# Expert output biases kept one per partition and picked by a block of ones, and the second layer norm's statistics moved into the attention stage

## The edit

The biases `b2` now lie one expert per partition, in a tile of their own (`b2_in`, 16 partitions x 256). `b2_r` holds their high parts on partitions 0 to 15 and the low parts on 32 to 47. The expert is picked by the stationary operand: `pick_r[u]`, a 128 x 128 block with ones in rows `e` and `32 + e`, which ScalarE writes once per expert. The high cast leaves `prepare` and stands in turn 16 of attention. Since `b2_in` no longer borrows the space of two expert weights, all four first weights are loaded without waiting for `prepare`.

The statistics of the second layer norm are taken on VectorE in attention turn `i` for pair `i - 5`, between `a_xn` and the wait for the softmax's exponentials; GpSimd makes the factor and the offset with a power and stores them for all 32 sequences. Attention has one more turn on account of this (lag 5). Cross keeps only the third layer norm's statistics, and ScalarE writes `x_q` ahead of the router's exponentials and of `x_hl` instead of after them.

```diff
@@ constants
+    for e in range(EXPERTS):
+        c[[e, 32 + e], C_PICK + e] = 1.0
@@ joined
     attention.peeled(PAIRS + 3)
+    attention.peeled(PAIRS + 4)
     cross.head(begin=2)
@@ loads
-            sp.dma_start(b2_in, b2.rearrange("(a e) d -> a e d", a=1)).then_inc(ld_b2.sem, 16)
-            for e in range(2):
+            sp.dma_start(b2_in[:], b2).then_inc(ld_b2.sem, 16)
+            for e in range(4):
                 load_w(sp, e, e)
             sp.wait_ge(setup.sem, setup.at(0))
-            for e in (2, 3):
-                load_w(sp, e, e)
@@ GpSimd, attention
+                if on(5):
+                    pool.wait_ge(q_stats.sem, q_stats.at(i - 5))
+                    pool.tensor_tensor(q_var[:], q_mv[:, :, 1], eps[:, 0:2], ALU.add)
+                    pool.tensor_tensor(q_neg[:], q_mv[:, :, 0], minus[:], ALU.mult)
+                    pool.drain()
+                    pool.tensor_tensor(q_rs[:], q_var[:], half[:, 0:2], ALU.pow)
+                    pool.drain()
+                    pool.tensor_tensor(q_rstd[:, bass.ds(2 * (i - 5), 2)], q_rs[:], plus[:], ALU.mult)
+                    pool.tensor_tensor(q_mr[:, bass.ds(2 * (i - 5), 2)], q_neg[:], q_rs[:], ALU.mult
+                                       ).then_inc(q_norm.sem, 1)
@@ VectorE, attention
+                if on(5) and has(i - 6):
+                    dve.wait_ge(q_norm.sem, q_norm.at(i - 6))
                 if on(1):
                     dve.wait_ge(a_norm.sem, a_norm.at(i - 1))
...
+                if on(5):
+                    dve.drain()
+                    for b in range(2):
+                        dve.bn_stats(q_stat[:, b], res[:, bass.ds(2 * (i - 5) + b, 1), :].rearrange("p a d -> p (a d)")
+                                     ).then_inc(q_stats.sem, 1)
+                    dve.drain()
+                    for b in range(2):
+                        dve.bn_aggr(q_mv[:, b], q_stat[:, b]).then_inc(q_stats.sem, 1)
@@ VectorE, prepare
-                for half_ in range(2):
-                    at = slice(half_ * EXPERTS // 2, (half_ + 1) * EXPERTS // 2)
-                    dve.tensor_tensor(b2_r[32:33, at], b2_in[:, at], b2_r[0:1, at].bitcast(F32), ALU.subtract)
+                dve.tensor_tensor(b2_r[32:32 + EXPERTS], b2_in[:], b2_r[0:EXPERTS].bitcast(F32), ALU.subtract)
@@ VectorE, cross
-                if on(0):
-                    dve.bn_stats(n_stat[:, 0], seq(i))
                 if on(4):
-                    dve.bn_stats(n_stat[:, 1], seq(i - 4))
+                    dve.bn_stats(n_stat[:], seq(i - 4))
...
-                if on(0):
-                    dve.bn_aggr(n_mv[:, 0], n_stat[:, 0])
@@ ScalarE, attention
+                if isinstance(i, int) and i == PAIRS:
+                    act.wait_ge(cleared.sem, cleared.at(0))
+                    act.wait_ge(ld_b2.sem, ld_b2.at(0))
+                    act.copy(b2_r[0:EXPERTS], b2_in[:]).then_inc(b2_hi.sem, 1)
@@ ScalarE, prepare
-                act.wait_ge(ld_b2.sem, ld_b2.at(0))
-                act.copy(b2_r[0:1], b2_in).then_inc(b2_hi.sem, 1)
                 act.wait_ge(setup.sem, setup.at(0))
@@ ScalarE, cross
+                if on(0):
+                    if isinstance(i, int) and i < 3:
+                        act.wait_ge(q_norm.sem, q_norm.at(0 if i < 2 else PAIRS - 1))
+                    if has(i - 1):
+                        act.wait_ge(q_t.sem, q_t.at(i - 1))
+                    act.activation(x_q[:], seq(i), ACT.Identity, bias=q_mr[:, bass.ds(i, 1)],
+                                   scale=q_rstd[:, bass.ds(i, 1)]).then_inc(ln2_q.sem, 1)
                 if on(5):
                     act.wait_ge(pick4.sem, pick4.at(i - 5))
...
-                if on(0):
-                    act.wait_ge(mean_r.sem, mean_r.at(i))
-                    if has(i - 1):
-                        act.wait_ge(q_t.sem, q_t.at(i - 1))
-                    act.activation(x_q[:], seq(i), ACT.Identity, bias=n_mr[:, 0:1], scale=n_rstd[:, 0:1]
-                                   ).then_inc(ln2_q.sem, 1)
@@ ScalarE, experts
+            def biases(e, u):
+
+                act.copy(e_b1[:, u], b1_sb[:, bass.ds(e, 1)].rearrange("p a m -> p (a m)")).then_inc(b1_s.sem, 1)
+                act.copy(pick_r[u][:], picks[:, bass.ds(e, 1)].to_broadcast([P, P])).then_inc(b1_s.sem, 1)
@@ TensorE, experts
                     if m == 0:
-                        pe.matmul(ps_y[k], ones_r[:], b2_r[:, bass.ds(e, 1)].rearrange("p a d -> p (a d)"),
-                                  start=False, stop=False)
+                        pe.matmul(ps_y[k], pick_r[u][:], b2_r[:], start=False, stop=False)
```

More of the change, by code:

```diff
@@ L55 @@
 PAIRS = SEQS // 2
-NORMS = 2 + X_HEADS
+NORMS = 1 + X_HEADS
 GROUPS = X_DH + 1
@@ L64 @@
 C_SEL = C_THR + EXPERTS * TOKENS // ROWS
-C_END = C_SEL + 2 * X_HEADS
+C_PICK = C_SEL + 2 * X_HEADS
+C_END = C_PICK + EXPERTS
 HL_ROWS = 104
@@ L174, in decoder_layer @@
         centre = cst[:, C_CENTRE:C_CENTRE + P]
+        picks = cst[:, C_PICK:C_END]
         iota16 = cst[:, C_IOTA:C_IOTA + EXPERTS]
@@ L197, in decoder_layer @@
         rw = sb("rw", [P, CH, EXPERTS])
-        b2_r = sb("b2_r", [P, EXPERTS, DIM], F32R)
+        b2_in = sb("b2_in", [EXPERTS, DIM])
+        b2_r = sb("b2_r", [P, DIM], F32R)
+        pick_r = [sb(f"pick_r{u}", [P, P], F32R) for u in range(4)]
         ones_r = sb("ones_r", [P, P], F32R)
@@ L238, in decoder_layer @@
         a_res = step("a_res")
-        n_stat = sb("n_stat", [P, 2, 6])
-        n_mv = sb("n_mv", [P, 2, 2])
+        n_stat = sb("n_stat", [P, 6])
+        n_mv = sb("n_mv", [P, 2])
+        q_stat = sb("q_stat", [P, 2, 6])
+        q_mv = sb("q_mv", [P, 2, 2])
+        q_var = sb("q_var", [P, 2])
+        q_rs = sb("q_rs", [P, 2])
+        q_neg = sb("q_neg", [P, 2])
+        q_rstd = sb("q_rstd", [P, SEQS])
+        q_mr = sb("q_mr", [P, SEQS])
+        minus = sb("minus", [P, 2])
+        plus = sb("plus", [P, 2])
         n_var = sb("n_var", [P, X_HEADS])
@@ L248, in decoder_layer @@
         n_ln = sb("n_ln", [P, NORMS])
-        n_mr = sb("n_mr", [P, 2])
+        n_mr = sb("n_mr", [P, 1])
         x_q = sb("x_q", [P, DIM])
@@ L315, in decoder_layer @@
         warm = step("warm", 2)
+        q_stats = step("q_stats", 4)
+        q_norm = step("q_norm")
         variances = step("variances")
@@ L366, in decoder_layer @@
         w_in = sb("w_in", [P, 4, WN])
-        b2_in = w_in[0:1, 2:4, :].rearrange("p a (e d) -> p (a e) d", d=DIM)
         attention_memory = ExitStack()
@@ L424, in decoder_layer @@
         b2_hi = step("b2_hi")
-        b1_s = step("b1_s")
+        b1_s = step("b1_s", 2)
         w_hi_s = step("w_hi_s", 4)
@@ L580, in _ @@
             pool.memset(eps[:], EPS).then_inc(cst_ready.sem, 1)
+            pool.memset(minus[:], -1.0)
+            pool.memset(plus[:], 1.0)
+            pool.drain()
             pool.wait_ge(cst_ready.sem, cst_ready.at(0))
@@ L598, in attention @@
                     pool.memset(gw_t[:], 0.0).then_inc(cleared.sem, 1)
-            Stage(pool, PAIRS, 4, 2, attention).run()
+            Stage(pool, PAIRS, 5, 2, attention).run()
             pool.wait_ge(setup.sem, setup.at(0))
@@ L826, in cross @@
                 slot = (w + 3) % 4
-                norms = on(0) or on(4)
+                if on(4):
+                    dve.wait_ge(rsqrt.sem, rsqrt.at(i - 4))
                 if on(3):
@@ L832, in cross @@
                     dve.tensor_reduce(h_ss[:], h_sq[:], AX.X, ALU.add)
-                if norms and has(i - 1):
-                    dve.wait_ge(rsqrt.sem, rsqrt.at(i - 1))
-                if on(0):
-                    dve.bn_stats(n_stat[:, 0], seq(i))
                 if on(4):
-                    dve.bn_stats(n_stat[:, 1], seq(i - 4))
-                if norms:
+                    dve.bn_stats(n_stat[:], seq(i - 4))
+                if on(3) or on(4):
                     dve.drain()
-                if on(0):
-                    dve.bn_aggr(n_mv[:, 0], n_stat[:, 0])
                 if on(4):
-                    dve.bn_aggr(n_mv[:, 1], n_stat[:, 1])
+                    dve.bn_aggr(n_mv[:], n_stat[:])
                 if on(3):
@@ L847, in cross @@
                     dve.tensor_tensor(n_var[:], h_e2[:], h_ss[:], ALU.add)
-                if norms or on(3):
+                if on(3) or on(4):
                     dve.drain().then_inc(variances.sem, 1)
@@ L892, in cross @@
                                              ALU.add, ALU.add).then_inc(a_read.sem, 1)
[L893 to L896, removed]
+                if on(4):
+                    dve.wait_ge(rsqrt.sem, rsqrt.at(i - 3))
                     if on(5):
                         dve.wait_ge(ln3_x.sem, ln3_x.at(i - 5))
-                    dve.scalar_tensor_tensor(n_mr[:], n_mv[:, :, 0], -1.0, n_rstd[:, 0:2], ALU.mult, ALU.mult
+                    dve.scalar_tensor_tensor(n_mr[:], n_mv[:, 0:1], -1.0, n_rstd[:, 0:1], ALU.mult, ALU.mult
                                              ).then_inc(mean_r.sem, 1)
                 if on(3):
```

(53 more changed lines are left out.)

## The program it belongs to

```python
x = x + attention(layernorm(x))                 # 16 heads, softmax over the head's 16 columns
x = x + cross(layernorm(x), ctx, ctx)           # 8 heads, decays from a cumulative sum of gates
h = layernorm(x)
top4 of softmax(h @ router_w + router_b), renormalised to weights c[token, expert]
x = x + sum over e of (gelu(h @ w1[e] + b1[e]) @ w2[e] + b2[e]) * c[:, e]
```

## The kernel as it stood

| what | value |
|---|---|
| median of 3 runs | 997.18 us (996.88 to 997.81) |
| profiled execution, its own time | 1001.62 us |
| span of that execution | 999.8 us |
| mean granted TensorE clock | 0.954 of full speed |
| PE busy | 910.4 us (91%) |
| DVE busy | 654.9 us (65%) |
| ACT busy | 603.4 us (60%) |
| POOL busy | 450.7 us (45%) |
| PE busy, 25 to 120 us (attention) | 93.36 of 95 us |
| PE busy, 230 to 300 us (cross) | 67.22 of 70 us |

### Profiler output for the unedited kernel

How to read it: one execution, slowest core, us unless ns; L and a number is a source line. 1 busy time by engine, 2 the same in 40 slices (tenths; PEclk the granted TensorE clock), 3 DMA queues, 4 the chain that set the end, 5 groups by cost and what they waited for, 6 DMA issues and landing times.

```text
span 999.8 us, 26378 instructions
## 1 busy us (share of the span) xinstructions
PE 910.4 (91%) x7066; PEld 860.0 (86%) x7068; DVE 654.9 (65%) x2029; ACT 603.4 (60%) x1725; POOL 450.7 (45%) x590
## 2 busy tenths in 40 slices
PE   9999957999999999994688899979999999899995
PEld 6899947989889888882578899979999999899995
DVE  7877744788888888886255565555556565475553
ACT  4555544677766767774356566656666666475662
POOL 3211100055455555557134456554665646455665
PEclk9999978999999999995789999999999999999998
DMA  6400030133333333322676655654565655545554
GB/s 199 132 0 0 1 115 18 47 111 113 113 102 107 109 110 105 110 92 99 185 170 134 157 81 89 141 124 73 85 140 88 150 116 88 108 80 90 88 89 56
DMA packets 114707, 100.34 MB, mean 100 GB/s; under 512 B 31138, under 2 KB 106018, under 8 KB 114658
## 3 DMA queue, kind: packets, MB, share of 16 engines
q1 hardware_dynamic: 87682, 61.76, 22.0%
q0 software_dynamic: 26976, 38.03, 20.5%
HBM read 52.82 MB, written 46.92 MB: 100 GB/s over the span
## 4 chain that ended last, share of the span: by engine, by line
DMA 21%; PE 19%; issue 5%; DVE 4%; POOL 4%; DVEq 1%; SPq 1%; POOLq 1%; ACT 1%; ACTq 0%
DMA out_rows<-e_y,e_idx 19%; PE psum L1252 16%; DVE e_y L976 2%; DMA xt_rows<-routed_rows 2%; PE psum L1448 2%; POOL routed_rows L619 1%; POOL tick L631 1%; POOL out_rows L632 1%; PE psum L1474 1%; SPq L450 1%; DVE e_idx L975 0%; DVEq L975 0%; DVEq L450 0%; DMA routed_rows<-pay,r_dst 0%; ACT e_xh L1182 0%
## 5 line engine op out<-in xcount | busy, mean ns | idle before, releaser
L632 POOL DMA_INDIRECT out_rows<-e_y,e_idx x144 | 236.5, 1642 | 53.3 <-issue 48.6
L1252 PE MATMUL psum<-e_xh,w_parts 128*128 (+1 forms) x1152 | 246.9, 287 | 11.7 <-issue 7.6
L1252 PE MATMUL psum<-w_parts,e_hh 128*128 128x256 f32 x1152 | 229.5, 289 | 3.0 <-DVE e_hl L968 2.8
L1189 ACT ACTIVATE e_h<-psum,e_b 128x256 f32<-128x256 f32 x288 | 134.8, 474 | 160.7 <-PE psum L1252 128.7
L1252 PEld LDWEIGHTS psum<-e_xh,w_parts 128*128 128x128 f32 x1152 | 197.0, 193 | 14.0 <-issue 13.8
L1252 PEld LDWEIGHTS psum<-w_parts,e_hh 128*128 128x128 f32 x1152 | 178.5, 191 | 6.3 <-DVE e_hl L968 5.1
L1252 PE MATMUL psum<-e_xl,w_parts 128*128 (+1 forms) x576 | 164.8, 286 | 0.0
L1252 PE MATMUL psum<-w_parts,e_hl 128*128 128x256 f32 x576 | 162.9, 283 | 0.0
L619 POOL DMA_INDIRECT routed_rows<-pay,r_dst x128 | 126.9, 991 | 45.2 <-issue 44.6
L631 POOL TENSOR_TENSOR tick<-half 1x1 f32 (+1 forms) x144 | 47.1, 327 | 194.2 <-DVE e_y L976 147.5
L962 DVE TENSOR_TENSOR e_xl<-psum,e_xh 128x512 f32 (+1 forms) x73 | 50.4, 691 | 112.5 <-ACT e_xh L1182 108.1
(11 more groups left out here) (206 smaller groups left out, 1866.7 us busy)
## 6 DMA issues: line engine op xcount, KB each, us to landing
xt_rows<-routed_rows SPq DMA_DIRECT2D x73, 256.0 KB
w_in<-w SPq DMA_DIRECT2D x32, 512.0 KB, 5.1
routed_rows<-pad SPq DMA_DIRECT2D x16, 288.0 KB, 2.7
res<-x SPq DMA_DIRECT2D x16, 256.0 KB, 2.9
c_t<-ctx_t SPq DMA_DIRECT2D x32, 128.0 KB, 2.2
c_x<-ctx_t SPq DMA_DIRECT2D x128, 32.0 KB
out_rows<-res SPq DMA_DIRECT2D x32, 128.0 KB
xt_meta<-routed_rows SPq DMA_DIRECT2D x73, 32.0 KB
```

The source lines that it names most:

```text
L632: pool.indirect_dma_start(out, bass.IndirectOffsetOnAxis(ap=e_idx[k][:], axis=0), e_y[k][:], None, compute_op=ALU.add).then_inc(added[k].s ...
L1189: act.activation(e_h[:, m], ps_hid[m], ACT.Gelu, bias=e_b1[:, u, m:m + 1]).then_inc(hidden_s[m].sem, 1)
L1252: mm = pe.matmul(out_, a, b, start=(first and n == 0), stop=(last and n == len(todo) - 1))
```

## A guess before measuring

The prediction took the bias path to set the junction's end and TensorE to limit cross and attention. Its terms, -7.5 - 2.5 - 6 - 1 + 1 = -16 us, gave 981 us, range 973 to 989 us.

## On the chip

The edit saved 1.2% of the run time.

| | before | after |
|---|---|---|
| first comparison, medians | 997.18 us (996.88 to 997.81, 3 runs) | 986.53 us (982.67 to 987.05, 3 runs) |
| ratio, 95% interval | | 0.988 (0.984 to 0.992) |
| profiled execution, its own time | 1001.62 us | 986.53 us |
| span of that execution | 999.8 us | 984.8 us |
| PE / DVE / ACT / POOL busy | 910.4 / 654.9 / 603.4 / 450.7 us | 901.9 / 650.1 / 600.5 / 472.1 us |

The account below looks back on a forecast made before the run.

Parts of the forecast that it names:

- The prediction's 7.5 us for this gap: Junction: both bias instructions shrink to roughly 0.4 us each and the cast is issued earlier, 7.5 us off TensorE's idle time.
- 2.5 us for a clock that stays up behind a gap of 2 to 3 us: Behind the junction's gap: TensorE's clock should stay up instead of running at 1.2 GHz, worth another 2.5 us.
- 1 us for the first cross turns: Start of the cross stage: the first turns should save about 1 us more.
- the step that failed: Cross, TensorE nearly always busy: the wait for `x_q`, 0.3 us each, goes; ceiling 9.6 us over 32 sequences, 6 us taken.
- VectorE's lighter queue: Cross: VectorE loses a 418 ns statistic a turn; named beside `x_q`'s earlier place, without a term of its own.
- 1 us of loss: Attention: VectorE gains about 1.2 us of work a pair where it waited 1.06 us; TensorE is the limit, 1 us charged in all.
- 0 predicted: Experts: the block of ones is a short copy on a ScalarE with slack, the bias matmul keeps its size: 0.

## Looking back

### Why the prediction was right in time, and wrong in some of its steps

The forecast was 981 us (973 to 989), 16 us faster. Measured were 986.5 us in one comparison and 981.4 us in a longer one, both inside the range. By the moment when the expert stage begins the trace has 16.0 us, the very sum that was forecast, but that is partly luck: cross with its end gave 2.1 us less than its term, and the junction 0.6 us and attention 1.5 us more than theirs. The junction is here the time from the 14th cast `a_z2hi` of attention to the first `pay` of cross.

**The main cause: the biases' casts left the path between attention and cross.** Sixteen rows of biases on one partition cost 3.60 us of ScalarE and then 4.48 us of VectorE while TensorE stood idle for 10.04 us; on 16 partitions they cost 0.40 and 0.41 us, and the idle time was 2.76 us. With the bias part alone in the kernel before, the junction took 10.5 us less and the expert stage began 10.8 us earlier, of the 16.0 us that the whole change gives by that point. (By the medians it took 982.9 us against 996.5, as much as the whole change gained; those runs do not resolve what the statistics part adds to it.) The prediction's 7.5 us for this gap measured 7.3 us, which is what the two instructions lost in duration. The cost goes by the elements of one partition: 2,048 of them took 2.24 us on VectorE (4.48 us for two), 256 took 0.41 us. The Trainium skill, in "VectorE: DVE Perf Modes", section "First, the fixed hardware budget", describes the datapath as one lane for each of the 128 partitions; by that, 15 more partitions cost nothing, and these rows agree. Of the 10.5 us about 2 are left when the gap and the clock (an estimate, below) are taken off. Whether the earlier loads of two experts' weights had a share in them was not tried apart.

**The clock behind the gap.** Predicted were 2.5 us for a clock that stays up behind a gap of 2 to 3 us, and 1 us for the first cross turns. The junction as a whole was predicted to gain 11 us and gained 11.6 (61.76 to 50.19), but its terms were off. Behind the gap TensorE worked at 1.2 GHz for 5.8 us before, from the end of the gap at 136.5 us to 142.3 us, and for 3.4 us after (granted clock 0.58 from 130 to 134 us). At half speed the difference is worth about 1.2 us, an estimate from these stretches, and not 2.5. Six profiled kernels of this study have the gap of 2.76 us: in four of them the clock fell behind it, in two it stayed up, as the prediction had it for all. The statistics part alone, which leaves the gap at 10.03 us, took 3.5 us off the junction where the prediction had 1 us; what in it did so is not taken apart.

How long the junction takes goes with the clock. The whole change took 50.2 us there at a mean clock of 0.90, 47.8 us at 0.96 in another execution of the same kernel, and 47.5 us at 1.00 with the removed statistic put back as unused work, though that kernel had more to do. So some 2.7 us of the junction depend on where the clock falls, which differs between two executions of one program. The Trainium skill, "TensorE: Matmul & The Clock Gate", section "What's actually happening", says that the gate knows two levels only, and that its watch on the engine's activity does not start anew with the kernel. The stretches agree with the first: they show 0.50, 1.00, and values between only where a change can fall inside. The two executions of one program fit the second without proving it.

**The cross stage: the step that failed.** It was taken to be bound by TensorE, its idle 0.3 us a turn before the transpose of `x_q` to be the gain, and `x_q`'s earlier place the means, 6 us in all. Measured were 4.4 us (245.1 to 240.7 us for 27 turns), from something else. With `x_q` put back behind `x_hl` in the kernel after, the wait returned at 6.3 us in 26 turns and 27 turns took 241.1 us against 240.7. With the transposes of `pay` done twice, 0.24 us more for TensorE, the turn stayed at 8.91 us, so TensorE's amount of work was no limit, for all its 95% of busy time. With the removed statistic put back as unused work on VectorE, 27 turns took 244.7 us: 4.0 of the 4.4 us were gone. So what was gained is VectorE's lighter queue, which the prediction named but gave no term. How the turn is set is read from waits and from the chain of work: in most turns of before it is VectorE's own queue, end to end (in 230 us VectorE waited for another engine in 3 turns only, 1.8 us in all). After the change it is in part of the turns a ring of engines that wait for each other, a ring that leaves VectorE at `x_hl`, goes through TensorE's decay arguments and gates and ScalarE's `x_relu` to `x_ln`, and returns at `x_ncs`. In the kernel after, the chain of work that ended last shows one pass of it (start, us, what):

```profile
248.65 0.30 DVE x_hl L957
248.99 0.50 PE psum L1387
249.49 0.24 PE psum L1389
249.72 0.40 PE psum L1391 x4
250.12 0.40 PE psum L1402 x4
250.52 0.10 PE psum L1403
250.63 0.33 PE psum L1387
250.96 0.23 PE psum L1389
251.19 0.40 PE psum L1391 x4
251.59 0.95 PE psum L1414 x8
252.56 0.36 ACT x_relu L1164
252.92 0.25 ACTq L1166
253.24 0.31 ACT x_ea L1167
253.62 0.32 ACT x_ln L1169
253.96 0.41 DVE x_ncs L912
```

The next `x_hl` starts at 257.50 us, 8.85 us behind this one, and 8.85 us is also the median turn after. Taking 0.42 us of queue time off VectorE uncovered the ring after some 0.15 us. Of the 4.4 us, about 1.5 us are one turn of 10.50 us in the profiled kernel before (its neighbours took about 9 us), in which the mean clock was 0.66 over 4 us:

```profile
300.00:304.00 4.00, 4.00 (x27) 4.00 (x25) 2.27 (x7) 2.28 (x9) 3.07 (x5) 0.66 0.40 135
```

So the regular part of the gain is about 2.9 us, 0.11 us a turn, and the unused work cost rather more than that, 0.15 us a turn. The kernel with the bias part alone had two such turns (10.39 and 10.45 us); none of the five kernels profiled with the lighter cross stage had a turn over 9.2 us, but the one with the unused work had none over 9.7 us either. What makes the clock fall there stays open.

**Attention.** Predicted was 1 us of loss; the 14th `a_z2hi` came 0.5 us earlier, which means little, as it came anywhere from 125.0 to 126.6 us in the eight profiled executions. The pair took about 7.87 us before and after: the 1.0 us of statistics stands where VectorE had waited 1.06 us for the exponentials, and VectorE waited for GpSimd's power chain only once in 90 us, for 0.4 us.

**The expert stage: 0 predicted, 0 found, within its spread.** Eight profiled executions took from 516.7 us to 527.7 us for it, and kernels with the same expert code lie at both ends (516.7 with the bias part alone, 527.7 in the first profiled execution of the whole change). That spread is large enough to explain why three runs gave 10.7 us, a longer comparison 13.6 us (994.96 against 981.41) and the marks in the trace 16.0 us by the experts' begin; it is not shown run by run. A cost of the block of ones per expert is not seen, but one of a few microseconds could hide in the spread.

### What to carry to other kernels

A small operand that lies on one partition should be spread before it is worked on, above all in a block that every engine waits for: here 4,096 elements on one partition took 8 us of two engines one after the other, and TensorE waited. Idle time before an instruction of an engine that is 95% busy is no gain by itself. Put the wait back, or add work to that engine, and see whether the turn changes, since in a ring of engines the wait moves on to the next operand. And where a late stage varies by 11 us between executions, compare the time of a mark ahead of it.

### What was not expected of the hardware

In the kernel with the unused statistic, a second statistic behind a first one took 0.33 us of VectorE's queue and not the 0.42 us that its row says, and a second aggregation 0.09 us and not 0.18: the rows of one engine overlap, and a sum of durations overstates what taking one away frees.

In the junction of the kernel after TensorE's clock fell although no wait was longer than 2.8 us. In the first profiled execution of the kernel after it fell a second time at 143 us, at the end of a wait of 2.45 us (start, us, group, idle before):

```profile
143.47 2.01 PE L1354 MATMUL psum<-a_vt,a_pn 128*128 128x128 f32 x8 [2.45 <-DVE a_pn L764]
146.43 1.22 PE L1414 MATMUL psum<-x_qt,gw_t 128*128 128x128 f32 x4 [0.52 <-ACT x_qt L1128]
```

The eight matmuls of `L1354` took 2.01 us here, where the undisturbed attention turns before needed 1.06 us. The length of the wait alone does not decide it: in the kernel with the unused statistic TensorE waited 2.76 and 2.46 us at the same places, and the clock stayed at 1.00 through the whole junction.
